# Attention token loop: value projection moved to the head of its own turn, row maxima ahead of normalizing, reordered ScalarE and VectorE queues, variances by aggregating instructions

### What does this kernel compute?

```python
def _L0_attn_ref(features, ...):              # features: [64, 193, 128], 8 heads of 16
    x = _layernorm(features, ln_g, ln_b)
    q_s, k_s, v_s = heads(x @ wq + bq), heads(x @ wk + bk), heads(x @ wv + bv)
    ...
    logits = logits_s - pdist2 * pscale[None, :, None, None]
    attn = jax.nn.softmax(logits, axis=-1)
    out_s = jnp.einsum('bhij,bhjd->bhid', attn, v_s)
    return out_s.transpose(0, 2, 1, 3).reshape(b, l, c) @ wo + bo

def _L0_ffn_ref(x, gate_w, w1, w3, w2, sw1, sw3, sw2):
    scores = jax.nn.sigmoid(xf @ gate_w.T)
    top_scores, top_idx = jax.lax.top_k(scores, 2)      # position of each row in its expert by a running count
    ...
    shared = jax.nn.silu(xf @ sw1) * (xf @ sw3) @ sw2
    return (shared + routed).reshape(bs, slen, d)

h = h + _L0_attn_ref(_layernorm(h, axis=-1), ...)
h = h + _L0_ffn_ref(_layernorm(h, axis=-1), ...)
```

### What was edited?

- TensorE: `values` (projection of the values) leaves step 7 of the turn before and stands in step 0 of the pair's own turn, behind the turning. The transposes of the second normalization go to bank 1 of `pb`, the router to bank 0. `attention_out` stands ahead of the last `add_squares`.
- ScalarE: the values are copied out in step 0. The copies of the heads' outputs (`heads`) stand behind the exponentials of their step.
- VectorE: in step 0 the maxima stand ahead of `normed2`. The second statistics are split: `bn_stats` stay in step 6, the rest stands in step 7 behind the maxima. `text` moves from step 1 to step 0, `heads_normed` from step 5 to step 4, and the reading of the positions from step 4 to step 3.
- Variances: six small VectorE operations on the row statistics are replaced by four `bn_aggr`.

```diff
--- before.py
+++ after.py
@@ -591,7 +591,7 @@
         own_t, own_f, own_b, own_c = sem("dve_text"), sem("dve_front"), sem("dve_back"), sem("dve_routing")
         preset = sem("preset")
         block = own.enter_context(nc.Block())
-        STEPS_F, STEPS_B, STEPS_C = 5, 6, 14
+        STEPS_F, STEPS_B, STEPS_C = 2, 3, 14
         SENT = 16 * 2 * TILES
         PRESET = 7
 
@@ -825,14 +825,14 @@
             def normed2(s, xf):
                 pe.wait_ge(xf_ready, s + 1)
                 for j in range(TILES):
-                    last = T.transpose(pb[:, 0, ROWS * j:ROWS * j + ROWS], xf[:, j, :], ident[0:ROWS, 0:ROWS])
+                    last = T.transpose(pb[:, 1, ROWS * j:ROWS * j + ROWS], xf[:, j, :], ident[0:ROWS, 0:ROWS])
                 last.then_inc(xfT_mm, 1)
 
             def router(s):
                 pe.wait_ge(xfT_ready, s + 1)
                 pe.wait_ge(h1_ready, s + 1)
                 for j in range(TILES):
-                    last = T.matmul(pb[0:ROWS, 1, E1 * j:E1 * j + E1], lhsT=xfT[:, ROWS * j:ROWS * j + ROWS],
+                    last = T.matmul(pb[0:ROWS, 0, E1 * j:E1 * j + E1], lhsT=xfT[:, ROWS * j:ROWS * j + ROWS],
                                     rhs=m.gatew[:, :], start=True, stop=True)
                 last.then_inc(rt_mm, 1)
 
@@ -878,12 +878,17 @@
                     if h in (2, 4, 6):
                         weighted_values(r, h // 2 - 1, vx2[p])
                     turned(r, h)
+                    if h == 0:
+                        if back:
+                            pe.wait_ge(oT_ready, q)
+                        values(r)
                     if h == 0 and routing:
-                        pe.wait_ge(v_ready, r + 1)
+                        pe.wait_ge(h1_ready, s + 1)
                         normed2(s, xf2[p])
                     if h == 0 and ahead:
                         embed(r + 2)
                     if h == 0 and routing:
+                        pe.wait_ge(v_ready, r + 1)
                         router(s)
                     if h == 1 and routing:
                         gate_up(s)
@@ -904,16 +909,12 @@
                         add_squares(f, h - 2)
                     if h == 5 and back:
                         heads_normed(q, pb)
+                    if h == 6 and back:
+                        attention_out(q, pb)
                     if h == 6 and front:
                         add_squares(f, 3)
-                    if h == 6 and back:
-                        attention_out(q, pb)
                     if h == 7 and ahead:
                         tokens(r + 2)
-                    if h == 7 and front:
-                        if back:
-                            pe.wait_ge(oT_ready, q + 1)
-                        values(f)
 
             T.matmul(pb[0:ROWS, 1, 0:HID], lhsT=ones[0:1, 0:ROWS], rhs=m.bo_row[:, :], start=True, stop=True
                      ).then_inc(bob_mm, 1)
@@ -923,7 +924,6 @@
             for k in range(4):
                 project(1, k)
                 add_squares(1, k)
-            values(1)
             scores(1, 0, q_2[1], k_2[1])
             pe.wait_ge(qk_ready, 8)
             embed(2)
@@ -1013,11 +1013,11 @@
 
             def normed2(s):
                 act.wait_ge(xfT_mm, s + 1)
-                A.activation(xfT[:, :], pb[:, 0, 0:COLS], ACT.Copy).then_inc(xfT_ready, 1)
+                A.activation(xfT[:, :], pb[:, 1, 0:COLS], ACT.Copy).then_inc(xfT_ready, 1)
 
             def router(s):
                 act.wait_ge(rt_mm, s + 1)
-                A.activation(er[:, :, :].rearrange("p j e -> p (j e)"), pb[0:ROWS, 1, 0:TILES * E1], ACT.Exp,
+                A.activation(er[:, :, :].rearrange("p j e -> p (j e)"), pb[0:ROWS, 0, 0:TILES * E1], ACT.Exp,
                              scale=-1.0).then_inc(er_ready, 1)
 
             def gate(s):
@@ -1029,20 +1029,22 @@
                 f, q, s = r + 1, r - 1, r - 2
                 for h in range(8):
                     turned(r, h)
-                    if h == 0 and back:
-                        heads(q, 3, osb2[1 - p])
+                    if h == 0:
+                        values(r, vx2[p])
                     if h == 0 and routing:
                         normed2(s)
                     if h == 0 and ahead:
                         conv(r + 2)
-                    if h in (2, 4, 6):
-                        heads(r, h // 2 - 1, osb2[p])
                     if 2 <= h < 5 and front:
                         squares(f, h - 2)
                     if h < 7:
                         probs(r, h + 1)
                     elif front:
                         probs(f, 0)
+                    if h == 0 and back:
+                        heads(q, 3, osb2[1 - p])
+                    if h in (2, 4, 6):
+                        heads(r, h // 2 - 1, osb2[p])
                     if h == 0 and routing:
                         router(s)
                     if h == 1 and routing:
@@ -1059,8 +1061,6 @@
                         projected(f, 3, q_2[1 - p], k_2[1 - p])
                     if h == 7 and ahead:
                         tokens(r + 2)
-                    if h == 7 and front:
-                        values(f, vx2[1 - p])
 
             act.wait_ge(bob_mm, 1)
             A.activation(bob[:, :], pb[0:ROWS, 1, 0:HID], ACT.Copy).then_inc(bob_ready, 1)
@@ -1070,7 +1070,6 @@
             for k in range(4):
                 squares(1, k)
                 projected(1, k, q_2[1], k_2[1])
-            values(1, vx2[1])
             probs(1, 0)
             conv(2)
             tokens(2)
@@ -1093,19 +1092,16 @@
                 if not isinstance(sent, int) or sent >= 1:
                     dve.wait_ge(scattered, SENT * sent)
 
-            def variance(step, x, st, mv):
-
+            def row_sums(step, x, st):
                 for j in range(TILES):
                     ins = V.bn_stats(st[:, j, :], x[:, j, :])
                 step(ins)
-                V.tensor_tensor(mv[:, :, 0], st[:, :, 1], st[:, :, 4], ALU.add)
-                step(V.tensor_tensor(mv[:, :, 1], st[:, :, 1], st[:, :, 4], ALU.subtract))
-                V.tensor_scalar(mv[:, :, 0], mv[:, :, 0], 0.5, None, ALU.mult)
-                step(V.scalar_tensor_tensor(out=mv[:, :, 1], in0=mv[:, :, 1], scalar=HID / 4.0, in1=mv[:, :, 1],
-                                            op0=ALU.mult, op1=ALU.mult))
-                step(V.tensor_tensor(mv[:, :, 1], mv[:, :, 1], st[:, :, 2], ALU.add))
-                step(V.tensor_tensor(mv[:, :, 1], mv[:, :, 1], st[:, :, 5], ALU.add))
-
+
+            def variance(step, st, mv):
+                dve.nop(nofuse=True)
+                for j in range(TILES):
+                    ins = V.bn_aggr(mv[:, j, :], st[:, j, :])
+                step(ins)
 
             def one_hot(f):
                 dve.wait_ge(y_loaded, 16 * f + 16)
@@ -1126,8 +1122,9 @@
             def statistics(step, f):
 
                 dve.wait_ge(h_sb_ready, f + 1)
-                variance(step, h_sb, st, mv)
-                step(V.tensor_scalar(vv[:, :], mv[:, :, 1], (1.0 + EPS) / HID, EPS * EPS, ALU.mult, ALU.add),
+                row_sums(step, h_sb, st)
+                variance(step, st, mv)
+                step(V.tensor_scalar(vv[:, :], mv[:, :, 1], 1.0 + EPS, EPS * EPS, ALU.mult, ALU.add),
                      var_ready, f + 1)
 
             def normed(f):
@@ -1159,9 +1156,12 @@
                 step(V.tensor_tensor(flat(h1), m.hres[:, bass.ds(q - 1, 1), :, :].rearrange("p a j c -> p (a j c)"),
                                      pb[0:ROWS, 1, :], ALU.add), h1_ready, q + 1)
 
+            def row_sums2(step):
+                row_sums(step, h1, st2)
+
             def statistics2(step, q):
-                variance(step, h1, st2, mv2)
-                step(V.tensor_scalar(vv2[:, :], mv2[:, :, 1], 1.0 / HID, EPS, ALU.mult, ALU.add), var2_ready, q + 1)
+                variance(step, st2, mv2)
+                step(V.tensor_scalar(vv2[:, :], mv2[:, :, 1], EPS, None, ALU.add), var2_ready, q + 1)
 
             def normed2(q, xf, scattered, sent):
                 dve.wait_ge(rs2_ready, q + 1)
@@ -1216,7 +1216,7 @@
                 step(V.tensor_tensor(m.hres[:, bass.ds(s - 1, 1), :, :].rearrange("p a j c -> p (a j c)"), flat(h1),
                                      pb[0:ROWS, 0, :], ALU.add), hres_ready, s + 1)
 
-            def slots(step, s, sli, scattered, sent):
+            def positions(step, s):
                 dve.wait_ge(pos_mm, s + 1)
                 pos = pb[0:ROWS, 1, 0:TILES * E1].rearrange("p (j e) -> p j e", j=TILES)
                 V.tensor_copy(m.carry[:, :], pb[0:1, 1, TILES * E1:TILES * E1 + E1])
@@ -1224,6 +1224,8 @@
                                      cview(m, "eoff1", ROWS)[:, None, :].broadcast_to([ROWS, TILES, E1]), ALU.add))
                 step(V.scalar_tensor_tensor(out=apb[:, :, :], in0=pos, scalar=float(CAP), in1=ap_[:, :, :],
                                             op0=ALU.is_lt, op1=ALU.mult), pos_read, s + 1)
+
```

(15 more changed lines are left out.)

### What does the profiler show before the change?

How to read it: one execution, slowest core, us unless ns; L and a number is a source line. 1 busy time by engine, 2 the same in 40 slices (tenths; PEclk the granted TensorE clock), 3 DMA queues, 4 the chain that set the end, 5 groups by cost and what they waited for, 6 DMA issues and landing times. The chain is left out here.

```text
span 2827.3 us, 45841 instructions
## 1 busy us (share of the span) xinstructions
PE 2530.5 (90%) x14510; PEld 1654.2 (59%) x14510; DVE 1839.7 (65%) x5279; ACT 1241.7 (44%) x2948; POOL 1598.3 (57%) x1004
## 2 busy tenths in 40 slices
PE   7968999898999999999939069999999999999998
PEld 6754666666666666666626045665555555555565
DVE  1312676667666666666534268888888888888852
ACT  0005766666666666666504023333333333333332
POOL 0000255555555555555660687777788777777721
PEclk9987999999999999999759579999999999999999
DMA  7830000000000000000019122221222222222210
GB/s 277 358 114 4 7 17 17 15 16 15 13 11 12 11 9 8 8 8 4 5 43 318 16 62 64 63 61 50 56 63 62 61 63 63 63 63 63 63 52 31
DMA packets 175098, 163.26 MB, mean 58 GB/s; under 512 B 114486, under 2 KB 162439, under 8 KB 167482
## 3 DMA queue, kind: packets, MB, share of 16 engines
q1 hardware_dynamic: 49826, 115.06, 11.5%
q0 software_dynamic: 114688, 23.11, 5.9%
q10 hardware_dynamic: 10520, 24.27, 2.2%
HBM read 128.46 MB, written 36.28 MB: 58 GB/s over the span
## 5 line engine op out<-in xcount | busy, mean ns | idle before, releaser
L672 POOL DMA_INDIRECT scratch_buf<-xf,slot_i x256 | 559.2, 2184 | 82.1 <-issue 74.6
L1596 POOL DMA_INDIRECT s_gathered<-scratch_y,s_slots x256 | 565.1, 2207 | 54.0 <-issue 50.4
L1817 ACT ACTIVATE s_silu<-s_gate_ps 128x388 f32<-128x388 f32 x512 | 252.7, 494 | 670.7 <-PE s_gate_ps L1718 668.4
L1144 DVE TENSOR_REDUCE minus_maxima<-scores 97x4 f32<-97x772 f32 x256 | 246.0, 961 | 305.1 <-PE scores L769 297.6
L1986 DVE TENSOR_TENSOR s_hidden<-s_silu,s_up_ps 128x388 f32<-128x388 f32 x512 | 286.1, 563 | 221.5 <-PE s_up_ps L1723 207.9
L1718 PE MATMUL s_gate_ps<-s_xgT,tok 128*128 128x388 f32 x1024 | 427.8, 499 | 0.6
L1723 PE MATMUL s_up_ps<-s_x_expert,tok 128*128 128x388 f32 x1024 | 418.7, 491 | 10.2 <-POOL s_x_expert L1605 10.2
L1731 PE MATMUL s_moe_ps<-s_hidden,wd 128*128 128x388 f32 x1024 | 417.9, 490 | 0.0
L995 ACT ACTIVATE probs_rows<-scores,minus_maxima 97x193 f32<-97x193 f32 x1024 | 349.5, 438 | 46.0 <-DVE minus_maxima L1144 46.0
L1002 ACT ACTIVATE probs<-scores 97x776 f32<-97x776 f32 x256 | 209.2, 817 | 316.0 <-PE scores L782 315.1
L1605 POOL TENSOR_TENSOR s_x_expert<-s_xgT,s_w_all 128x388 f32<-128x388 f32 x256 | 260.9, 1020 | 81.8 <-PE s_up_ps L1723 54.0
(11 more groups left out here) (333 smaller groups left out, 3859.2 us busy)
## 6 DMA issues: line engine op xcount, KB each, us to landing
s_w_all<-scratch_buf SPq DMA_DIRECT2D x32, 1552.0 KB, 6.2
patches<-in_xpat SPq DMA_DIRECT2D x14, 2432.0 KB, 9.5
scratch_buf<-zrow ACTq DMA_DIRECT2D x8, 1024.0 KB, 32.4
x_rows<-scratch_buf SPq DMA_DIRECT2D x16, 512.0 KB, 5.3
scratch_y<-x_out ACTq DMA_DIRECT2D x16, 512.0 KB, 6.7
patches<-in_xpat ACTq DMA_DIRECT2D x2, 2432.0 KB, 16.3
scratch_buf<-xf,slot_i POOLq DMA_INDIRECT x256, 5.2
x_w<-in_w SPq DMA_DIRECT2D x16, 256.0 KB, 6.3
```

Source lines behind the costliest of these rows:

```text
L672: nc.gpsimd.indirect_dma_start(out=d["buf1"], out_offset=bass.IndirectOffsetOnAxis(ap=sli[:, n:n + 1], axis=0), in_=xf[:, n % TILES, :], i ...
L1596: nc.gpsimd.indirect_dma_start(out=ga2[p][:, n, :], out_offset=None, in_=d["y1"], in_offset=bass.IndirectOffsetOnAxis(ap=sl2[p][:, n:n + 1 ...
L1817: A.activation(sg[k % 2][:, :], g_ps[k % 2][:, 0:COLS], ACT.Silu).then_inc(sg_ready, 1)
```

### What were the times without the change?

| what | value |
|---|---|
| median of 3 runs | 2814.06 us (2808.1 to 2830.54) |
| profiled execution, time / span | 2829.16 us / 2827.3 us |
| busy share of the span | PE 90%, DVE 65%, POOL 57%, ACT 44% |
| one turn, from one eviction of the values to the next (926.0 and 963.6 us) | 37.6 us |
| stretch from 888 to 926 us: PE, ACT, DVE busy | 35.91, 25.58, 25.80 us |
| granted TensorE clock, 916 to 928 us | 1.00 |
| granted TensorE clock, 928 to 935 us, in slices of 1 us | 0.54, 0.50, 0.50, 0.50, 0.50, 0.50, 0.54 |
| mean of `work<-wv,xT` (values), eight matmuls a turn | 273 ns |
| mean of `work<-xfT,sw` (gate and up), four matmuls a turn; least of them | 693 ns; 489 ns |
| `xh` (normalizing), four instructions a turn, mean | 745 ns; `xf`, of the same shape: 341 ns |

### What was predicted before the run?

The prediction took TensorE to bound the token loop, busy for 792.49 of 850 us. It took 37 us for waits and 34 us for the clock off 2814 us, giving 2743 us, range 2695 to 2795.

### Faster or slower?

The edit saved 3.1% of the run time.

The changed kernel takes 2720.24 us (median of 4, 2718.65 to 2736.18) against 2812.21 us (median of 4, 2808.10 to 2830.54): a ratio of 0.9686, 95% interval 0.9643 to 0.9728, or 92 us less. The profiled executions took 2719.57 us (span 2717.8) and, before, 2829.16 us (span 2827.3); the spans of this pair lie 109.5 us apart, since the profiled run of before is at the slow end of its range.

The account below looks back on a forecast made before the run.

Parts of the forecast that it names:

- the two waits it began with: TensorE in the token loop: 0.84 us before the turning at the turn's border, and 13.7 us in 23 times for normalized heads.
- The maxima ahead of the small operations remove the wait at the border.: VectorE at the turn's border: maxima start about 1.2 us earlier, so the turning's wait of 0.84 us a turn goes.
- The values behind the turning fill TensorE.: TensorE at the turn's border: eight matmuls, about 1.0 us, move from ahead of the wait to behind it.
- The aggregating instructions and other reorderings save time that isn't on the path.: VectorE and ScalarE in the token loop: time saved there was off the path and got no term in the sum.
- The size of the waits.: TensorE in the token loop: 0.84 + 0.60 = 1.4 us a turn, 1.2 taken; over some 31 turns 37 us.
- The wait for the normalized heads: TensorE in the token loop: 13.7 us in 23 times should go, since their normalizing moves one step ahead.
- The clock.: Token loop: with the border gap mostly filled, half of 2.2 us lost a turn returns, 1.1 us x 31 = 34 us.
- The rival that was named: Step 0 of TensorE: new gap, clock falls in all turns, 2848 us; chance of slower by over 1%: 0.08.

### Why the prediction held for the time and not for its reasons

The forecast was 2743 us, range 2695 to 2795, and the kernel took 2720. The direction was right, TensorE bounds the loop, and the two waits it began with are real and went away. The reason given for the gain was not right.

**Main cause.** The gain comes from the side work of VectorE and TensorE that was made shorter or sooner: the variances by aggregating instructions, the normalizing of the heads, the text and the reading of positions one step sooner, and the attention output ahead of the last squares. With these alone, and with values and maxima where they were, the kernel took 2709.7 us against 2809.0, ratio 0.964; the whole change took 2720.2 against 2812.2. In the loop the turn then takes 32.6 us with 0.66 us of waits on TensorE (15.1 us in 23 turns), where a turn of before at full clock took 35.8 us with 3.4 us of idle time. How this divides among the five pieces was not measured apart, but the traces place four of them. With the text moved out of the way, the first normalization starts 1.33 us sooner relative to TensorE's work (0.25 us behind the start of the gate and up matmuls, where it was 1.58), and the wait for it, 1.24 us, is gone. With the normalizing of the heads one step sooner the wait for that, 13.7 us in 23 turns, is gone. The other two act at the turn's border. The residual starts 0.66 us sooner relative to the next scores, since the attention output goes first, and residual to maxima takes 0.47 us less with four aggregating instructions (157 ns each) in place of six small operations. Together 1.13 us: more than the 0.84 us that TensorE waited there. For the reading of positions the traces show no wait that went. Whether the other two moves together, without this side work, would have gained anything was not run.

**"The maxima ahead of the small operations remove the wait at the border."** Wrong step. In the changed kernel the maxima do start 1.8 us sooner relative to their scores (1.38 us behind their start, 3.19 before), and alone the new place of the maxima does remove the wait of 0.84 us, but it puts the second normalization behind, TensorE waits 1.8 us for that instead, and the kernel took 2876 us, 67 more than before. Undone in the changed kernel, the time was 2707 us and the turn 32.4 us instead of 33.5. So the piece that the prediction built on costs time, with the rest of the change as without it, and the wait at the border goes without it too.

**"The values behind the turning fill TensorE."** Half right. Moved alone they gave 2835 to 2927 us: nothing was gained, since TensorE came to the same late exponentials sooner and waited up to 1.3 us for them. They pay only together with the new place of the maxima: with the values at the end of the turn again, the changed kernel took 2809 us. TensorE then waited 1.28 us for the second normalization, and the granted clock fell to 0.50 behind the wait, 0.90 on average; its waits, 1.5 us a turn in all, were no longer than the changed kernel's 1.8, so what it lost is the clock. The values fill a gap that another part of the change opens. With the side work done, the four combinations read 2710 us (neither), 2707 (values), 2809 (maxima), 2720 (both). ScalarE's new place for the copies of the heads is in the last three and not in the first; values and this together made no difference of note (2710 and 2707).

**"The aggregating instructions and other reorderings save time that isn't on the path."** Wrong, and this is where the gain was. VectorE was busy for only 65% of the span, yet its operations between residual and maxima stood in line ahead of what TensorE waited for. The share of busy time hid this; the timeline of the border had it.

**The size of the waits.** 1.2 us a turn were put down, 2.3 us were gained at equal clock (35.8 to 33.5 us). Idle time of TensorE gave 1.6 of them: four waits of together 3.4 us went or shrank, and new ones of 0.7 us for the second normalization and 0.5 us before the scores came, so that 1.8 us are left. What the forecast didn't have on the side of the gain is the wait for the first normalization, 1.24 us in a turn of before at full clock and 0.46 us after. The profiled run of before shows it in only 9 of some 20 turns: in a turn at low clock TensorE is late itself, and that wait vanishes. The other 0.7 us shows as busy time, and no run tells why. The wait for the normalized heads went away as forecast.

**The clock.** 34 us were put down, from the 0.94 of the profiled run. That run was at the slow end of its kind: its mean clock over the span was 0.929, where most runs of before had 0.943 to 0.947 and took 2799 to 2809 us. Two small matmuls put into the gap at the border of the kernel before, to keep TensorE busy there, left the time where it was (2811.9 against 2808.9 us), though its profiled loop ran at a clock of 1.00. In the medians the clock is worth some 10 to 20 us of the 92. Both ends are estimates: the median of before less its fastest run gives 10 (2808.9 - 2798.7), and what 31 turns of 2.3 us leave of the 92 gives 21, part of which may lie ahead of the loop. So the shorter turn at equal clock gave about 71 us (31 turns of 2.3) where 37 were put down, and the clock less than the 34 put down for it. Two terms that missed in opposite directions gave a sum near the result, and that is luck.

**The rival that was named** (a new gap in the first step, clock down in all turns, 2848 us) did not happen to the whole change: its new gap is 0.7 us, and the clock stayed at 1.00. It did happen with the maxima moved alone (a gap of 1.8 us, clock 0.89, 2876 us) and with the values put back in the changed kernel (1.28 us, clock 0.90), which took 2809 us and not 2848, as most of the waits elsewhere were gone.

### What carries over to other kernels?

In a loop where several pipelines share in-order queues, find the operation that TensorE waits for and walk back along the other engine's queue. What stands between its input and its output there is on the path, whatever that engine's busy share; making it shorter or sooner beat moving it behind, because moved work has a consumer too. Read the waits in turns at full clock, since a slowed TensorE hides waits that return once it is fast, and take the clock's share from several runs. Try the parts of a change alone: two of three made this kernel slower, and the third was faster than the whole by 10 us in all, and by 25 us in the loop.

### What did the runs show of the hardware?

The clock fell after gaps far shorter than the stretch that it then cost. In the changed kernel with the values put back, TensorE was idle for 1.28 us until 931.69 us and for 0.17 us before 932.84; from 934 us the clock stood at 0.50, for some 6.7 us. With the maxima moved alone a gap of 1.8 us went with a mean of 0.89 over the loop. But the kernel before shows turns with the same gaps of 0.84 and 0.44 us at a clock of 1.00 and at 0.50, and with two small matmuls put into its first gap it waited 1.24 us for the first normalization in every turn at a clock of 1.00. So the length of a gap alone does not decide, and what else does stays open.

Where the second normalization stands in VectorE's queue changes its duration. Its four instructions took 1.11 us in a row while GpSimd was idle, and 2.08 us in the changed kernel, where one of them took 1.31 us (its median is 0.34) beside GpSimd's addition of 1.28 us that had started 0.04 us earlier. The Trainium skill, "SBUF — State Buffer", section "Who interferes with whom", has VectorE's two-port instructions and GpSimd exclude each other for a whole instruction, and names `tensor_scalar` among those that can take both ports. The trace agrees: the stalled instruction ends 0.07 us behind the addition (904.60 + 1.31 against 904.56 + 1.28). With the maxima late again, the four ran ahead of the addition and took 1.11 us; on average one took 341 ns there and 591 ns in the changed kernel. That is a part of the 1.1 us a turn which the maxima's new place costs.
